# Scan mixer of a sequence kernel: projection and grouped convolution merged into one set of taps, preparation laid over 38 half states

## The diff under test

- The input projection of the convolved half and the grouped convolution are both linear, so their product is formed once at the start: `win` transposes the projection's weights, `tap` multiplies them with the four convolution taps, and `tapped` overwrites `conv`. The convolution then reads the normalised input itself (`n_fm`, three zero columns ahead of it), and the 4 lifts of that half are gone; the 4 lifts of the gate half stay. The 4 x 4 x 2 matmuls per batch of the convolution keep their shape and number.
- The order of steps is a table: the preparation runs from half state -11 to 27 of the batch ahead of its own, its products from -6 on, and its convolution from -3. The evictions (`TAKE`) stand at the head of the half state after the one that made the product.
- Bank 6 serves conv, mix and step, bank 7 flip, lift, back, proj and side: two products can be under way, one in each bank.
- `u` has three buffers (two before), the broadcast rows `Bs` two (three before); `n_tm` and `n_fm` have space of their own.

The diff, cut to its core:

```diff
-        self.win = ar.take([2, 1024])
+        self.win_z = ar.take([2, 512])
...
-        self.xs = ar.take([4, 515])
+        self.n_tm = ar.take([4, 256])
+        self.n_fm = ar.take([2, 515])
...
-        self.u = [ar.take([4, 512]) for _ in range(2)]
+        self.u = [ar.take([4, 512]) for _ in range(3)]
+        self.win_x = self.u[2][:, 0:2, :]
+        self.win_t = self.u[2][:, 2:4, :].rearrange("p a (b c) -> p (a b) c", c=256)
...
-        self.Bs = [ar.take([512]) for _ in range(3)]
+        self.Bs = [ar.take([512]) for _ in range(2)]
...
+        self.rings = [m.ring([m.banks[6 + r]], len(first[r]), r) for r in range(2)]
...
+    TAKE = ("flipped", "conved", "lifted", "mixed", "stepped", "sided", "gate", "back_to_x")
+
+    RINGS = {"conv": 0, "mix": 0, "step": 0, "flip": 1, "lift": 1, "back": 1, "proj": 1, "side": 1}
+
+    def bank(self, *step):
+
+        ring = self.rings[self.RINGS[step[0]]]
+        r = self.uses[self.RINGS[step[0]]][step]
+        return ring.buf(r), ring.over(r), ring.done(r - 1) if r else None
...
+    PREP = (
+        (-11, ("stats",)), (-10, ("rstd",), ("minus",)), (-9, ("norm",)), (-6, ("flip", 0)),
+        (-5, ("flipped", 0), ("flip", 1)), (-4, ("flipped", 1)), (-3, ("conv", 0, 0), ("conv", 0, 1)),
+        (-2, ("conv", 0, 2), ("conv", 0, 3)), (-1, ("conv", 0, 4)), (0, ("conv", 0, 5), ("conv", 0, 6)),
+        (1, ("conv", 0, 7), ("conv", 1, 0)), (2, ("conved", 0), ("conv", 1, 1)), (3, ("conv", 1, 2), ("conv", 1, 3)),
+        (4, ("conv", 1, 4), ("conv", 1, 5)), (5, ("conv", 1, 6)), (6, ("conv", 1, 7), ("conv", 2, 0)),
+        (7, ("conved", 1), ("conv", 2, 1), ("conv", 2, 2)), (8, ("conv", 2, 3)), (9, ("conv", 2, 4), ("conv", 2, 5)),
+        (10, ("conv", 2, 6), ("conv", 2, 7)), (11, ("conved", 2), ("conv", 3, 0)), (12, ("conv", 3, 1), ("conv", 3, 2)),
+        (13, ("conv", 3, 3), ("conv", 3, 4)), (14, ("conv", 3, 5)), (15, ("conv", 3, 6), ("conv", 3, 7)),
+        (16, ("conved", 3), ("silu",)), (17, ("mix",)), (18, ("mixed",)), (19, ("side",), ("step", 0)),
+        (20, ("spill",), ("sided",), ("stepped", 0), ("step", 1), ("lift", 0)),
+        (21, ("stepped", 1), ("step", 2), ("lifted", 0), ("lift", 1)), (22, ("stepped", 2), ("step", 3), ("lifted", 1)),
+        (23, ("stepped", 3), ("soft",)), (24, ("clip",), ("lift", 2)), (25, ("du",), ("lifted", 2)), (26, ("lift", 3)),
+        (27, ("lifted", 3)))
+    END = (
+        (7, ("back", 0)), (8, ("gate", 0), ("back", 1)), (9, ("gate", 1), ("back", 2)), (10, ("gate", 2), ("back", 3)),
+        (11, ("gate", 3)), (12, ("proj", 0, 0), ("proj", 0, 1), ("proj", 0, 2)),
+        (13, ("proj", 0, 3), ("proj", 0, 4), ("proj", 0, 5)), (14, ("proj", 0, 6), ("proj", 0, 7)), (15, ("back_to_x", 0)),
+        (16, ("proj", 1, 0), ("proj", 1, 1), ("proj", 1, 2)), (17, ("proj", 1, 3), ("proj", 1, 4), ("proj", 1, 5)),
+        (18, ("proj", 1, 6), ("proj", 1, 7)), (19, ("back_to_x", 1)))
+
+    FIRST, LAST = -3, 16
...
+        K, out = 16 * NB, [("win",), ("won",)]
+        first = min(at for at, *_ in self.PREP)
+        for h in range(first - 32, 2 * K + 32):
+            b, j = divmod(h, 32)
+            k, f = divmod(h, 2)
+            if h == self.FIRST - 32:
+                out += [("tap", w) for w in range(4)] + [("tapped", w) for w in range(4)]
+            if h == -4:
+                out += [("fill", 0, 0), ("fill", 0, 1), ("drive", 0, 0), ("drive", 0, 1)]
+            pieces = [(what, y, *rest) for y in range(NB) for at, *steps in self.END if at == h - 32 * (y + 1)
+                      for what, *rest in steps]
+            pieces += [(what, x, *rest) for x in range(NB) for at, *steps in self.PREP if at == h - 32 * (x - 1)
+                       for what, *rest in steps]
+            out += [step for step in pieces if step[0] in self.TAKE]
+            if k in range(K):
+                out.append(("recur", k, f))
+            if f and k - 2 in range(K):
+                out.append(("add", k - 2))
+            if k - 1 in range(K):
+                out.append(("turn", k - 1, f))
+            if k + 1 in range(1, K):
+                out.append(("drive", k + 1, f))
+            if k + 2 in range(1, K):
+                out.append(("fill", k + 2, f))
+            out += [step for step in pieces if step[0] not in self.TAKE]
...
-            if k >= 3:
-                e.wait_ge(s["hin"], 2 * (k - 3) + 2)
-            e.dma_start(self.Bs[k % 3], self.scr[b % 2][n:n + 1, :].partition_broadcast(128)).then_inc(self.d_B[k % 3], 16)
-
-        self.walk(mixed=mixed, fill=fill)
+            if k >= 2:
+                e.wait_ge(s["hin"], 2 * (k - 2) + 2)
+            e.dma_start(self.Bs[k % 2], self.scr[b % 2][n:n + 1, :].partition_broadcast(128)).then_inc(self.d_B[k % 2], 16)
...
+        def win():
+            e.wait_ge(s["d_win"], 16)
+            for c in range(4):
+                for kb in range(2):
+                    ins = e.transpose(m.banks[c // 2][:, (c % 2) * 256 + kb * 128:(c % 2) * 256 + (kb + 1) * 128],
+                                      self.win_x[:, kb, c * 128:(c + 1) * 128], ident)
+            ins.then_inc(s["win_t"], 1)
+
+        def tap(w):
+            e.wait_ge(s["win_t"], 3)
+            e.wait_ge(s["d_conv"], 64)
+            if w == 3:
+                e.wait_ge(*self.over("flip", 0, 1))
+            for kb in range(2):
+                for g in range(2):
+                    for k in range(2):
+                        ins = e.matmul(m.banks[2 * w + kb][:, g * 256:(g + 1) * 256],
+                                       self.win_t[:, 2 * g + k, kb * 128:(kb + 1) * 128],
+                                       self.conv[:, w, k, g * 256:(g + 1) * 256], start=k == 0, stop=k == 1)
+            ins.then_inc(s["taps"], 1)
+
         def bank(*step):
-            r = self.use(*step)
-            if r >= 2:
-                e.wait_ge(*ring.done(r - 2))
-            return ring.buf(r)
+            o, over, before = self.bank(*step)
+            if before:
+                e.wait_ge(*before)
+            return o
...
+        def conv(b, c, i):
+            w, k = divmod(i, 2)
+            if i == 0:
+                bank("conv", b, c)
+                e.wait_ge(s["tapped"], 8)
+                for kb in range(2):
+                    e.wait_ge(*self.over("flip", b, kb))
+            ins = e.matmul(self.bank("conv", b, c)[0], self.conv[:, w, k, c * 128:(c + 1) * 128], self.n_fm[:, k, w:w + 512],
+                           start=i == 0, stop=i == 7)
+            if i == 7:
+                ins.then_inc(s["made0"], 1)
...
+        def won():
+            e.wait_ge(s["win_t"], 1)
+            e.activation(self.win_t[:, 0:2, :].rearrange(FLAT), m.banks[0], ACT.Copy).then_inc(s["win_t"], 1)
+
+        def tapped(w):
+            e.wait_ge(s["taps"], w + 1)
+            e.activation(self.conv[:, w, 0, :], m.banks[2 * w], ACT.Copy).then_inc(s["tapped"], 1)
...
         def flipped(b, kb):
+            if b:
+                e.wait_ge(*self.made("conv", b - 1, 3))
+                e.wait_ge(*self.made("lift", b - 1, 3))
+            evac(self.n_fm[:, kb, 3:515], "flip", b, kb)
+
+        def lifted(b, c):
             if b >= 2:
-                e.wait_ge(s["hin"], 32 * (b - 1))
-            evac(self.n_fm[b % 2][:, kb, :], "flip", b, kb)
-
-        def lifted(b, c):
-            if c < 4:
-                evac(self.xs[:, c, 3:515], "lift", b, c)
-            else:
-                if b >= 2:
-                    e.wait_ge(s["prod"], self.use("proj", b - 2, 1) + 1)
-                evac(self.zs[b % 2][:, c - 4, :], "lift", b, c)
+                e.wait_ge(*self.made("proj", b - 2, 1))
+            evac(self.zs[b % 2][:, c, :], "lift", b, c)
```

More of the change, by code:

```diff
@@ L251, in __init__ @@
         self.steps = self.order()
[L252 to L258, removed]
+        first = {}
+        for what, *at in self.steps:
+            ring = self.RINGS.get(what)
+            if ring is not None and (what not in ("conv", "proj") or at[2] == 0):
+                uses = first.setdefault(ring, {})
+                uses[(what,) + tuple(at[0:2])] = len(uses)
+        self.uses = first
+        self.rings = [m.ring([m.banks[6 + r]], len(first[r]), r) for r in range(2)]
+        self.d_B = [m.sem(f"a_d_B{i}") for i in range(2)]
         self.s = {n: m.sem("a_" + n) for n in (
-            "d_win", "d_conv", "d_rest", "d_scr", "pads", "neg", "moments", "rstd", "nb", "n_tm", "prod", "gate", "u",
+            "d_win", "d_conv", "d_rest", "d_scr", "pads", "neg", "win_t", "tapped", "taps", "moments", "rstd", "nb", "n_tm", "made0", "made1", "gate", "u",
             "raw", "delta", "du", "hin", "decay", "scan", "turn_d", "turn_a", "ysum", "yprod", "yadd", "yp")}
@@ L264, in h @@
         return self.hh[(2 * k + f) % 8]
[L266 to L301, removed]
@@ L303, in order @@
-    def order(self):
[L305 to L341, removed]
@@ new lines, in over @@
+    def over(self, *step):
+        n = self.RINGS[step[0]]
```

(89 more changed lines are left out.)

93 lines of the change are left out of this document (42 added, 51 removed).

## The computation

```python
x = L0_attn_x                                   # (8, 512, 256)
x = x + _L0_attn_ref(_layernorm(x, axis=-1), ...)   # changed here
x = x + _L0_ffn_ref(_layernorm(x, axis=-1), ...)
x = x + _L1_attn_ref(_layernorm(x, axis=-1), ...)
x = x + _L1_ffn_ref(_layernorm(x, axis=-1), ...)

def _L0_attn_ref(x, W_in, conv_k, conv_b, W_x, W_dt, b_dt, A_log, D, W_out):
    # D_INNER, D_STATE, DT_RANK, D_CONV = 512, 16, 64, 4
    xz = x @ W_in                               # (256, 1024)
    xs, res = jnp.split(xz, 2, axis=-1)
    xc = conv_general_dilated(xs, conv_k, window_strides=(1,), padding=[(D_CONV - 1, 0)],
                              feature_group_count=2) + conv_b
    u = silu(xc)
    dbc = u @ W_x
    dt_raw, Bm, Cm = dbc[..., :64], dbc[..., 64:80], dbc[..., 80:]
    delta = clip(softplus(dt_raw @ W_dt + b_dt), 0.001, 0.1)
    dA = exp(delta[..., None] * -exp(A_log))
    dBu = delta[..., None] * u[..., None] * Bm[:, :, None, :]
    # h = dA_t * h + dBu_t ; y_t = sum over n of h * C_t     (scan over the positions)
    y = y + u * D
    return y * silu(res) @ W_out
```

## The kernel as it stood

| what | value |
|---|---|
| median of 3 runs | 3602.28 us (3601.49 to 3608.86) |
| the profiled execution | 3604.23 us, span 3602.4 us |
| mean granted TensorE clock | 0.879 of full speed |
| busy: PE, DVE, ACT, POOL | 2952.8, 2180.3, 1553.7, 1261.8 us |
| first scan starts | 82.6 us |
| last scan starts | 1125.3 us |
| weights are loaded beside (PEld) | 1787.9 us |

### Profiler output for the unedited kernel

One profiled execution on the slowest core, in us unless ns is written; L12 is line 12 of the kernel. 1 busy time (PEld: TensorE's weight loads), 2 busy tenths in 40 slices (PEclk: granted clock), 3 DMA queues, 4 the chain that ended last, 5 costly groups with the idle time before them and its releaser, 6 DMA issues.

```text
span 3602.4 us, 41192 instructions
## 1 busy us (share of the span) xinstructions
PE 2952.8 (82%) x13902; PEld 1787.9 (50%) x13966; DVE 2180.3 (61%) x3946; ACT 1553.7 (43%) x2290; POOL 1261.8 (35%) x737
## 2 busy tenths in 40 slices
PE   6877877877865478888885499995889987899999
PEld 2444554554554245555555266663444444566666
DVE  1677777777786355555545322222677776677776
ACT  3656656656653134444441011113777775111111
POOL 1788788788796221111101411101112100101000
PEclk9877977977956799999996699997899998999999
DMA  3101110100111444445526000001000001000000
GB/s 107 35 31 32 33 31 32 33 32 30 33 36 46 69 69 69 65 71 72 72 33 189 14 24 24 24 17 46 11 7 12 7 1 53 7 7 6 12 7 12
DMA packets 102653, 136.16 MB, mean 38 GB/s; under 512 B 13777, under 2 KB 75985, under 8 KB 101297
## 3 DMA queue, kind: packets, MB, share of 16 engines
q1 hardware_dynamic: 97088, 124.70, 15.8%
q0 software_dynamic: 5360, 8.82, 0.9%
HBM read 107.58 MB, written 25.91 MB: 37 GB/s over the span
## 4 chain that ended last, share of the span: by engine, by line
PE 62%; DVE 12%; issue 9%; ACT 9%; POOL 4%; DMA 1%; SPq 1%; DVEq 0%; ACTq 0%; POOLq 0%
PE PS L1291 7%; PE PS L2064 6%; PE PS L416 6%; PE PS L2082 5%; PE PS L447 4%; PE PS L1311 3%; PE PS L1652 3%; PE PS L851 3%; DVE Z L613 3%; PE PS L1701 2%; ACT Z L1805 2%; PE PS L919 2%; PE PS L465 2%; PE PS L1659 2%; PE PS L405 1%
## 5 line engine op out<-in xcount | busy, mean ns | idle before, releaser
L663 POOL TENSOR_TENSOR Z<-Z 128x1024 f32<-128x1024 f32 x256 | 606.5, 2397 | 144.3 <-PE PS L447 72.8
L613 DVE TENSOR_TENSOR_SCAN Z<-PS,Z 128x1024 f32<-128x1024 f32 x256 | 583.5, 2280 | 33.3 <-ACT PS L553 33.3
L447 PE MATMUL PS<-Z 128*128 128x128 f32 x2048 | 356.3, 328 | 142.0 <-DVE Z L626 98.4
L447 PEld LDWEIGHTS PS<-Z 128*128 128x128 f32 x2048 | 293.8, 170 | 279.0 <-issue 121.3
L553 ACT ACTIVATE PS<-Z 128x511 f32<-128x511 f32 x512 | 331.2, 682 | 30.5 <-DVE Z L613 30.1
L568 ACT ACTIVATE Z<-PS,Z 128x512 f32<-128x512 f32 x256 | 175.7, 686 | 356.3 <-PE PS L447 297.2
L1003 ACT ACTIVATE Z<-PS 128x512 f32<-128x512 f32 x320 | 188.3, 594 | 322.4 <-PE PS L901 321.3
L1083 DVE TENSOR_REDUCE Z<-PS 128x1 f32<-128x512 f32 (+2 forms) x384 | 183.3, 508 | 203.1 <-PE PS L877 198.6
L2064 PE MATMUL PS<-Z 128*128 128x512 f32 x576 | 273.5, 600 | 17.8 <-DVE Z L2197 17.8
L674 POOL TENSOR_TENSOR Z<-Z 128x1024 f32<-128x1024 f32 x120 | 284.5, 2371 | 3.3 <-ACT Z L568 3.2
L626 DVE SCALAR_TENSOR_TENSOR Z<-PS,Z 128x512 f32<-128x512 f32 x240 | 175.9, 733 | 166.6 <-PE PS L447 166.6
(11 more groups left out here) (261 smaller groups left out, 5138.7 us busy)
## 6 DMA issues: line engine op xcount, KB each, us to landing
Z<-rows_b SPq DMA_DIRECT2D x128, 256.0 KB, 3.1
Z<-scr SPq DMA_DIRECT2D x256, 128.0 KB, 7.5
scr<-Z SPq DMA_DIRECT2D x32, 384.0 KB, 3.2
Z<-in_L_ffn_expert_wv SPq DMA_DIRECT2D x4, 2048.0 KB, 17.3
rows_y<-Z SPq DMA_DIRECT2D x35, 128.0 KB, 1.7
Z<-in_L_attn_x SPq DMA_DIRECT2D x8, 512.0 KB, 8.8
Z<-in_L_ffn_expert_proj SPq DMA_DIRECT2D x4, 1024.0 KB, 14.9
rows_n<-Z SPq DMA_DIRECT2D x8, 512.0 KB, 13.6
```

The costliest lines, as they stand in the source:

```text
L447: ins = e.transpose(o[:, c * 128:(c + 1) * 128], self.h(k, c // 2)[:, c % 2, i * 128:(i + 1) * 128], ident)
L613: e.tensor_tensor_scan(h, a, h, 0.0, ALU.mult, ALU.add).then_inc(s["scan"], 1)
L663: e.tensor_tensor(self.h(k, f), self.du[b % 2][:, 2 * f:2 * f + 2, :], b3(self.Bs[k % 3], 1, [128, 2, 512]), ALU.mult).then_inc(s["hin"], 1)
```

## Forecast, written ahead of the run

POOL's own work, 116.8 us per batch, was taken as the limit; with 7 us of stops, periods fall from 135 to about 124. Seven save 77 us, the start costs 8: 69 us less, 3533 us, range 3500 to 3578.

## Timing with the edit

The kernel now needs 2.9% less time.

The kernel took 3496.64 us (median of 3 runs, 3494.09 to 3512.24) against 3602.28 us before: a ratio of 0.9714, 95% interval 0.9666 to 0.9761. It is faster by 105.6 us and lies 3.4 us under the lower end of the predicted range.

A forecast was written before the change was run, and what follows sets the result against it.

The forecast's parts named there:

- The floor: Scan mixer: POOL's own work per batch, 116.8 us, so a period can fall from 135 to about 117 at best.
- the 7 us per batch on top of that floor: Mixer batches: PE's stops at each reuse of single banks plus late turns, 7 us, making a period of about 124.
- 77 were forecast: Mixer: seven periods that hold a preparation, each 11 us shorter, 77 us less.
- a stop at each clip: Before the du product in the mixer: POOL stands idle at each clip, 73.9 us.
- the B buffers: Mixer: two B buffers should cost nothing, as POOL spends over 4.8 us on a state.
- 10.5 us per batch off TensorE's work: Mixer: half of the projection's 32 passes leave PE, about 10.5 us per batch; PE's remaining 96 must fit under 117.
- The start: Before the first scan: taps against projection left out, and some evictions, 8 us more.
- the 21 allowed: Start of the kernel: the taps' 64 passes of 256 columns cost at most 21 us.
- The rival: Mixer: PE idles in pieces, clock falls from 0.8 towards 0.59, 139 us per batch, about 3640 us; slower 0.08.

## Looking back

### Why the prediction was right in its direction and wrong in its size

**The main cause of the measured gain.** GpSimd (POOL) makes the inputs of the scans, and its own work is the floor of a batch, about 113 us. Two things held it up in each of the seven batches that prepare another. Its waits fell from 144.3 to 11.0 us: 72.8 to 10.9 us for transposes that stood behind piled-up products and evictions in TensorE's order, and 71.4 to 0 us for B rows whose loads stood behind a waiting store in SyncE's queue. The stretch from the first to the last scan became 124.1 us shorter, and a middle batch now takes 116 us, of which POOL works 113.4. The two hid each other. With only the store moved later in the kernel before, the wait for rows vanished and the wait for transposes grew to 132.2 us; the kernel took 3593.42 us, 12 us less, so the transposes alone keep nearly the whole loss. With only the store moved back to its early place in the changed kernel, the wait for rows came back, 74.1 us, and the time was 3554.36 us, some 55 us more, so the rows alone keep about half of it.

**The floor was right in kind and too high in size.** The prediction said that POOL's own work, 116.8 us, is the least that a batch could fall to from 135 us. It is the right limit, but the sum added up the durations of POOL's records, and these overlap: a fill or an addition lasts 2.37 us in the changed kernel and the next one starts 2.32 us after it. By the starts the work is about 113.4 us, the busy time of a batch there. (The fills also became a little shorter, 2.367 in place of 2.397 us.) The period measured, 115.7 us, lies under the prediction's floor although POOL still waits in it.

**The step that failed is the 7 us per batch on top of that floor.** They were to cover TensorE's stops at each reuse of its single banks and transposes that come late. The changed kernel has 10.9 us of POOL waiting for transposes in the whole mixer, 1.4 us per batch, and 2.6 us of a batch in the middle in which POOL does nothing for whatever reason. The stops do occur (the convolution waited 34.2 us in all for evictions), but POOL hardly felt them. So a period came to 116 and not 124 us: some 4.4 us of the difference are this term and some 3.4 us the floor. The scans gave back 124.1 us where 77 were forecast.

**The account of the waits was wrong too.** The prediction took the 73.9 us of idle time before the du product for a stop at each clip. It was a single wait, from the launch to the first batch: the list of waits has it as 73.9 us in one instance. (In the changed kernel there is a stop at the clips, of 1.2 us in most batches.) The real second stop stood in the row of the fills: of their 144.3 us of idle time 72.8 are for transposes, and the other 71.4 for the B rows the prediction passed over; it spoke of the B buffers only to say that two of them would cost nothing. That was so: the changed kernel has no wait for rows with two. What had delayed the rows, with three buffers, was the store ahead of the loads, issued at 443.6 us in one batch once its wait was over, with POOL idle from 437.4 to 448.5. A sum that put both waits down as removable, 144.3 / 7 = 20.6 us of 135, would have come to 114.4 us by itself.

**What was said of the merge was half right.** The prediction took 10.5 us per batch off TensorE's work as one of the means. With the merge alone, in the old order, the kernel took 3616.11 us, slower than before by 0.23% (interval 0.07 to 0.38%): the start became 12.4 us longer and the batches no shorter. With the new order and the four removed projections put back in every batch, it took 3532.49 us, about 33 us over the full change when each is taken against its own runs of before; of that the scans are 27.5 us. The taps at the start, which this kernel still makes, are the price to set against it. So the merge gives something only once the order lets POOL set the pace.

**The long reach counted for little.** A batch is 32 half states long. With the transposes of the input and the convolution squeezed into half states 0 to 15 of a batch, in place of -6 to 15, the time was 3506.28 us. Some 10 us of the whole hang on the early start, though a batch in the middle took 119.5 us in place of 116. With the merge and the late store in the old order the time was 3599.1 us, so nearly 99 of the 105.6 us need the new table and what comes with it: evictions one half state later, one bank for each kind of product and the third buffer of `u`. Which share belongs to each of these was not tried apart and stays open. From the code, the table's early convolutions need the third buffer: with two, the eviction would overwrite what the last batch's gate has yet to read.

**The start was undersized.** The prediction gave it 8 us more; it was 19.4. TensorE's timeline in the changed kernel (start, duration) shows the taps, the first and the last convolution of the first batch, and its mix (the product of `u` with `W_x`):

```profile
19.85 14.97 PE L405 MATMUL PS<-Z 128*128 128x256 f32 x64
35.60 7.14 PE L437 MATMUL PS<-Z 128*128 128x512 f32 x16 [0.78 <-DVE Z L619]
...
59.34 7.14 PE L437 MATMUL PS<-Z 128*128 128x512 f32 x16 [0.78 <-ACT Z L516]
70.52 6.59 PE L447 MATMUL PS<-Z 128*96 128x512 f32 x8 [4.05 <-ACT Z L551]
```

The taps took 15.0 us, less than the 21 allowed. But the convolutions begin 10.4 us later than before: the taps take 6.4 us more than the projection whose place they hold, everything ahead of them ends 3.1 us later, and the first convolution waits 0.8 us for the taps to be copied. With one bank each further convolution waits 0.78 us for the last one's eviction, and they take 3.2 us longer in all, so that they end at 66.5 us in place of 52.9. Another 5.8 us lie between there and the first scan. Of these 2.9 are the mix: before it ran in 3.65 us at a granted clock of 1.00 (2.4 GHz), and here in 6.59 us at 0.56, near the lower level of 1.2 GHz, after TensorE had stood idle for 4.05 us. Behind it the steps and the lifts take turns with one bank each. At the end of the mixer the backs wait for their one bank in the same way, and its last products take 5.3 us longer, for which the prediction had no term. The start and the end together cost 24.7 us where 8 were forecast. That the whole time lies near the forecast is in part luck: this miss and the undersized gain go opposite ways.

**The rival did not come about.** The strongest way to a slower kernel was that spread-out work would leave TensorE idle in small pieces and lower its clock. The opposite happened. Busy time of the kernel before in two stretches of one batch (columns: PE, PEld, DVE, ACT, POOL busy, then the granted clock):

```profile
344.40:354.00 9.60, 5.61 (x24) 4.35 (x23) 7.63 (x5) 8.10 (x15) 9.60 (x5) 0.50 0.13 30
...
390.00:405.00 15.00, 15.00 (x82) 11.97 (x81) 12.82 (x11) 9.85 (x16) 15.00 (x8) 1.00 0.15 47
```

Before, the granted clock fell to 0.50, the 1.2 GHz level, in the stretch with transposes alone, and was at 1.00, 2.4 GHz, inside the pile; over a whole batch it was 0.79. With the products laid between the transposes it was 0.94 over a whole batch, and TensorE's busy time per batch fell from 108.8 to 92.5 us, more than the 10.5 us removed. In the last batch, which has no preparation between its transposes, it is still 0.64. The Trainium skill (TensorE: Matmul & The Clock Gate, section "What's actually happening") says that the throttled state is the default and that activity releases it; the 0.50 and 1.00 above agree.

**Outside the mixer** the four unchanged stages took 8.3 us less in the profiled execution; nothing here explains it, and the prediction had no term for it.

### What to carry to other kernels

When an engine sets the pace, add up its waits by releaser and by number of times: one long wait at the start is no stop per batch, and two releasers that each hold it once per batch can hide each other. Here the removal of one was worth 12 us while the other stood, and some 55 us once it was gone. Take the engine's own work from the distance between starts or from its busy time, as durations of records that overlap add up to too much. A store that waits for a product must not stand ahead of loads that the running work needs; give it a place of its own in the issuing engine's order, behind the product's eviction and behind a load. Lay preparation in small pieces between the urgent transposes and take each product out one step later; how early it begins mattered less here than that no pile forms. Before spending work at the start to save work in the loop, look whether the loop waits for that work at all.

### What the runs showed of the hardware

TensorE's busy time did not follow its work alone. In the kernel before it was busy for 108.8 of 135.0 us at a granted clock of 0.79. With the merge alone, 16 passes fewer per batch (10.5 us at their mean duration), it was still busy for 104.5 of 136.0 us at 0.78; with the full change for 92.5 of 116.0 us at 0.94; and with the 16 passes put back into the new order for 99.6 of 120.0 us at 0.93. Laying the same work between the transposes moved the clock more than the amount of it did.

Records of POOL that follow one another overlap in the profile. A fill is listed with 2.37 us, but three records start within 6.95 us, 2.32 us each, so that the durations of a batch add up to 115.7 us (32 x 2.367 + 15 x 2.363 + 4.53) where POOL was busy for 113.4.
